# Attention: the last query block's exponentials turned by VectorE in 32 by 32 squares and moved by DMAs

## The chip, the cores and the metric

The kernel runs on one core of one Trainium2 chip. The metric is the device time of one execution in microseconds; the median of three runs stands for a kernel. Matrix products run on TensorE (PE), elementwise work and reductions on VectorE (DVE), exponentials and copies on ScalarE (ACT), the scaling of results on GpSimd (POOL), and SyncE (SP) issues most of the DMAs. SBUF has 128 partitions, and the matmul results go to PSUM.

## The reference

It is one block of a model: a modulated layer norm, causal attention with a low-rank key and value path, a residual, a second modulated layer norm, and a mixture of 8 experts (two for each token) with a residual. B = 4, T = 1024, C = 256, 16 heads of 64. The part that the change touches is

```python
kv = (x @ w_kv_down) @ w_kv_up
q = (x @ w_q).reshape(Bx, Tx, N_HEAD, HEAD_SIZE)
att = jnp.einsum('bqhd,bkhd->bhqk', q, k) * scale
att = jnp.where(causal, att, -jnp.inf)
att = jax.nn.softmax(att, axis=-1)
y = jnp.einsum('bhqk,bkhd->bqhd', att, v)
```

## The kernel before

An opening computes the norm, the latents and the values. Then comes attention (`attend`), the output projection with the routing (`after`), and the experts (`experts`). Everything is float32; the scores are taken in split float32r parts.

Attention works on 32 pairs n: a batch and two heads. A pair has 16 units u: query block i = u // 2 (128 queries, so i from 0 to 7) of head h = u % 2. Because of the causal mask unit u has i + 1 key blocks, so that units 14 and 15 have eight each. For each unit TensorE computes the scores with the queries on the partitions (`score`, L735), VectorE subtracts the mask and takes the row maximum (`maximum`, L857), and ScalarE takes the exponential into `prob[:, u % 4]` (`exponent`, L813). The product with the values needs the keys on the partitions, so TensorE transposes each 128 by 128 block of exponentials into PSUM (`turn`, L746), four blocks to a round, and ScalarE or VectorE copies the round to `probT` (`take`, L821 and L868). Then `values` (L761) multiplies the value blocks by `probT` for both heads of a query block, and VectorE copies the result to `yT` (`result`, L881). The sums of the exponentials are inverted, turned, and spread by DMAs (`spread_scales`, L672), and GpSimd multiplies them in and stores the pair (L704).

The order is written out by hand. Each engine has one in-order list, the function `body(n, k)` of that engine, once for each pair. TensorE's body (L776) goes through the units u = 0 to 15: the score of unit u, the transposes of unit u - 2, on odd u the values of an older query block, and at u = 0, 2, 5, 7 a projection of the queries or keys of pair n + 1. The tail of pair n - 1 thus lies in the body of pair n: transposes of unit 14 at u = 0, of unit 15 at u = 1, values of block 6 at u = 1, values of block 7 at u = 3. VectorE and ScalarE follow the same order. SyncE's body (L683) has these DMAs, in this order: the values of pair n + 1 (`load_values`, waits for the last values of pair n - 1), the weights of pair n + 2, the layout of queries and keys of pair n + 1 (`lay_out`, L651: twice 12 SBUF to SBUF moves of 64 partitions by 512 columns), and the scales of pair n - 1. Waits are on semaphores, and an instruction that waits holds up everything behind it on its engine. `both` (L614) runs the first two and the last two bodies written out and the rest in a loop. After the last pair, each engine finishes the tail of pair 31, with two tiles of the output projection (`early_tile`) between its parts on TensorE; SyncE has the loads for that stage (`early_loads`, L1043) there.

Of the kernel before, what the change touches and what calls it, by code (L numbers as in the profile page):

```python
# [28 lines left out]
P = 128  # L29
B, T, C = 4, 1024, 256  # L30
H, D = 16, 64
# [520 lines left out]
BLOCKS = [u // 2 + 1 for u in range(UNITS)]  # L552
ROUNDS = [(n + 3) // 4 for n in BLOCKS]
FIRST_ROUND = [sum(ROUNDS[:u]) for u in range(UNITS + 1)]
# [5 lines left out]
LAG = 2  # L560
VALUES_LAG = 2
PROJECT_AT = (0, 2, 5, 7)
SCALES_AT = 11


def attend(nc, sb, sem, mem, shared, wq, wku, v_d, y_d, r_d, hT, latT, ident, causal, early_loads, early_tile):
# [16 lines left out]
    yT = cut.take(2 * T).rearrange("p (k t) -> p k t", k=2)  # L583
    scales = cut.take(T)
    nmax = sb("a_nmax", [P, 2, UNITS], ctx=mem)
    rsum = sb("a_rsum", [P, 2, UNITS], ctx=mem)
# [22 lines left out]
    scales_in = sem("a_scales_in")  # L609
    scaled = sem("a_scaled")  # L610
    QK = 12 * DMA
    NA, ND = ACT_BEFORE[NR], DVE_BEFORE[NR]
# [26 lines left out]
    def sync(sp):  # L639
# [32 lines left out]
        def spread_scales(n):  # L672
# [5 lines left out]
            for h in range(2):  # L678
                rows = r_d[ds(n, 1), :, :].rearrange("a (i h) q -> a h i q", h=2)[:, h, :, :]
                sp.dma_start(scales[h * D:(h + 1) * D, :].rearrange("p (i q) -> p i q", q=P),  # L680
                             rows.broadcast_to([D, QT, P])).then_inc(scales_in, DMA)

        def body(n, k):  # L683
            if not is_last(n):
                load_values(n + 1, 1 - k)
            if not (isinstance(n, int) and n >= NP - 2):
                load_weights(n + 2, k)
            if not is_last(n):
                lay_out(n + 1, 1 - k, 0)
                lay_out(n + 1, 1 - k, 1)  # L690
            if not is_first(n):
                spread_scales(n - 1)

        load_weights(0, 0)
# [4 lines left out]
        both(sp, body)  # L699
        early_loads(sp)  # L700
        spread_scales(NP - 1)

# [9 lines left out]
    def tensor(pe):  # L712
# [33 lines left out]
        def turn(n, u):  # L746

            pe.wait_ge(exp_done, UNITS * n + u + 1)
            for r in range(ROUNDS[u]):
# [9 lines left out]
                mm.then_inc(t_done, 1)  # L759

        def values(n, k, i):  # L761

            if i == 0:
                pe.wait_ge(v_ready[k], DMA * (half(n, k) + 1))
            end = FIRST_ROUND[2 * i + 2]
            pe.wait_ge(pT_act, NA * n + ACT_BEFORE[end])
            need(pe, pT_dve, ND * n + DVE_BEFORE[end])
            need(pe, y_copied, QT * n + i)
            for j in range(i + 1):
                for h in range(2):  # L770
                    mm = pe.matmul(p_y[h * D:(h + 1) * D, 0:P], vals[:, k, j, h * D:(h + 1) * D],  # L771
                                   probT[:, i % 2, h, j, :], start=(j == 0), stop=(j == i),
                                   skip_group_check=True)
            mm.then_inc(pv_done, 1)

        def body(n, k):  # L776
            for u in range(UNITS):
                score(n, k, u)
                if u >= LAG:
                    turn(n, u - LAG)  # L780
                elif not is_first(n):
                    turn(n - 1, UNITS + u - LAG)
                if u % 2 == 1:
                    i = (u - 1 - LAG - VALUES_LAG) // 2
                    if i >= 0:
                        values(n, k, i)
                    elif not is_first(n):
                        values(n - 1, 1 - k, QT + i)
                if u in PROJECT_AT and not is_last(n):
                    project(n + 1, 1 - k, PROJECT_AT.index(u))  # L790
                if u == SCALES_AT and not is_first(n):
                    turn_scales(n - 1)
# [4 lines left out]
        early_tile(pe, 0)  # L797
        turn(NP - 1, UNITS - 2)
        values(NP - 1, 1, QT - 2)
        turn(NP - 1, UNITS - 1)  # L800
        pe.wait_ge(invT_copied, NP - 1)
        turn_scales(NP - 1)
        early_tile(pe, 1)
        values(NP - 1, 1, QT - 1)

    def scalar(act):
# [6 lines left out]
        def exponent(n, k, u):  # L813
            w = BLOCKS[u] * P
            act.wait_ge(max_done, UNITS * n + u + 1)

            need(act, t_done, NR * n + FIRST_ROUND[u - 3] if u >= 4 else NR * (n - 1) + FIRST_ROUND[UNITS + u - 3])
            act.activation(prob[:, u % 4, 0:w], scor[:, u % 2, 0:w], ACT.Exp, scale=-1.0,  # L818
# [15 lines left out]
        def body(n, k):  # L834
            for u in range(UNITS):
                if u >= LAG:
                    take(n, u - LAG)
                elif not is_first(n):
                    take(n - 1, UNITS + u - LAG)
                exponent(n, k, u)  # L840
# [5 lines left out]
        both(act, body)  # L846
        take(NP - 1, UNITS - 2)
        take(NP - 1, UNITS - 1)

    def vector(dve):  # L850
# [17 lines left out]
        def take(n, u):  # L868

            i, h = u // 2, u % 2  # L870
            for r in range(ROUNDS[u]):
                at = FIRST_ROUND[u] + r
                if not BY_DVE[at]:
# [5 lines left out]
                                p_t[:, (at % 2) * 512:(at % 2) * 512 + blocks * P]).then_inc(pT_dve, 1)  # L879

        def result(n, k, i):  # L881
            dve.wait_ge(pv_done, QT * n + i + 1)
# [15 lines left out]
        def body(n, k):  # L898
            for u in range(UNITS):
                if u % 2 == 0:  # L900
                    i = (u - 2 - LAG - VALUES_LAG) // 2
                    if i >= 0:
                        result(n, k, i)
                    elif not is_first(n):
                        result(n - 1, 1 - k, QT + i)
                maximum(n, k, u)
                if u >= LAG:
                    take(n, u - LAG)
                elif not is_first(n):
                    take(n - 1, UNITS + u - LAG)  # L910
                if u - 1 in PROJECT_AT and not is_last(n):
# [6 lines left out]
        for r in range(4):  # L918
            part_low(0, r)
        both(dve, body)  # L920
        invert(NP - 1, 1)
        result(NP - 1, 1, QT - 3)
        take(NP - 1, UNITS - 2)
        result(NP - 1, 1, QT - 2)
        take(NP - 1, UNITS - 1)
        keep_scales(NP - 1)
# [673 lines left out]
```

## Time and profile before

| | |
|---|---|
| median of 3 runs | 1916.53 us (1914.65 to 1918.57) |
| the profiled execution | 1914.28 us |
| its span | 1912.6 us |
| PE busy | 1804.8 us (94%) |
| DVE busy | 1095.2 us (57%) |
| ACT busy | 832.7 us (44%) |
| POOL busy | 420.8 us (22%) |
| transposes, L757 | 2304 matmuls, 336.4 us |
| values, L771 | 4608 matmuls, 308.1 us |
| layout moves, qk<-parts | 768 DMAs of 128 KB |

The span is the time from the first to the last instruction; the execution is a little longer. Busy times of different engines lie beside each other. Matmuls are pipelined, so their busy times overlap, and the time that a stretch of them holds TensorE is read from the start of one group to the start of the next. A DMA has two times: that for which its issuing instruction holds SyncE's queue (SPq rows), and that from issue to landing.

### The profile page before, as it was taken

What the parts mean: (1) busy time and instruction counts of PE and PEld (TensorE: products, weight loads), DVE (VectorE), ACT (ScalarE), POOL (GpSimd) and SP (SyncE); (2) the same over time, 40 slices, a digit from 0 to 9 for tenths busy, and PEclk for the clock granted to TensorE, in tenths of its full rate; (3) what the DMA queues carried; (4) which work ended last, traced back from release to release, by engine and by line L of the source; (5) the groups of instructions that cost most, each with busy time, mean ns of one, the idle gap of its engine ahead of it and who ended that gap; (6) DMA issues with size and microseconds to landing.
All of it is one profiled execution on the core that took longest, in us unless ns stands there. A gap on an engine that the chain in (4) does not pass through costs nothing. (4 is left out here: it accounts for less than half of the span.)

```text
span 1912.6 us, 46370 instructions
## 1 busy us (share of the span) xinstructions
PE 1804.8 (94%) x13484; PEld 1476.3 (77%) x13485; DVE 1095.2 (57%) x3467; ACT 832.7 (44%) x2023; POOL 420.8 (22%) x484
## 2 busy tenths in 40 slices
PE   6979999999999999999999998996199999999997
PEld 3438777777777777877777787885199999999997
DVE  4637676666666666767676663888333333333332
ACT  1336666666666666666666663232011111111111
POOL 1100101010101001010101011377434343443433
PEclk9989999999999999999999999998599999999999
DMA  4675565757565665656575754679567777777774
GB/s 151 249 211 131 143 164 131 175 128 170 139 159 139 158 151 148 159 138 162 133 173 128 171 136 144 215 235 324 178 181 197 194 202 195 196 201 192 201 195 117
DMA packets 240453, 330.56 MB, mean 173 GB/s; under 512 B 24256, under 2 KB 159276, under 8 KB 240272
## 3 DMA queue, kind: packets, MB, share of 16 engines
q1 hardware_dynamic: 213456, 279.54, 52.8%
q0 software_dynamic: 21312, 42.98, 11.5%
q10 hardware_dynamic: 5632, 7.40, 1.1%
q8 instruction: 25, 0.41, 0.1%
q14 instruction: 28, 0.23, 0.0%
HBM read 173.05 MB, written 57.03 MB: 120 GB/s over the span
## 5 line engine op out<-in xcount | busy, mean ns | idle before, releaser
L863 DVE CUSTOM_DVE_ANT_0 arena<-p_s,causal 128x640 f32<-128x640 f32 (+7 forms) x512 | 385.6, 753 | 302.7 <-issue 237.9
L742 PE MATMUL p_s<-qk 128*128 128x512 f32 (+2 forms) x1536 | 451.4, 403 | 0.9 <-DMA qk<-parts 0.9
L818 ACT ACTIVATE arena<-arena,a_nmax 128x640 f32<-128x640 f32 (+7 forms) x512 | 398.9, 779 | 59.3 <-DVE a_nmax L863 51.9
L742 PEld LDWEIGHTS p_s<-qk 128*128 128x128 f32 x1536 | 260.0, 189 | 110.9 <-issue 74.4
L757 PE MATMUL p_t<-ident,arena 128*128 128x128 f32 x2304 | 336.4, 273 | 0.1
L831 ACT COPY arena<-p_t 128x512 f32<-128x512 f32 (+3 forms) x448 | 191.5, 457 | 269.4 <-PE p_t L757 269.4
L771 PE MATMUL p_y<-arena 128*64 128x128 f32 x4608 | 308.1, 278 | 0.0
L707 POOL TENSOR_TENSOR arena<-arena 128x1024 f32<-128x1024 f32 x32 | 75.3, 2352 | 991.5 <-DMA arena<-row_scales 991.5
L757 PEld LDWEIGHTS p_t<-ident,arena 128*128 128x128 f32 x2304 | 272.5, 140 | 27.1 <-ACT arena L818 0.5
L1524 ACT ACTIVATE e_hT<-e_ph,channels 128x128 f32<-128x128 f32 x284 | 81.0, 368 | 467.8 <-PE e_ph L1484 467.8
L771 PEld LDWEIGHTS p_y<-arena 128*64 128x64 f32 x4608 | 246.3, 136 | 42.8 <-issue 42.2
L1484 PEld LDWEIGHTS e_ph<-e_xT,e_w 128*128 128x128 f32 x2272 | 266.7, 193 | 7.1 <-DVE e_xT L1537 2.3
L1484 PE MATMUL e_ph<-e_xT,e_w 128*128 128x128 f32 x2272 | 267.3, 276 | 3.0 <-DMA e_w<-in_L_ffn_W_dram 2.0
L1495 PE MATMUL e_po<-arena,e_hT 128*128 x1136 | 257.1, 379 | 1.4 <-DVE e_ys L1543 0.8
L1495 PEld LDWEIGHTS e_po<-arena,e_hT 128*128 128x128 f32 x1136 | 210.3, 190 | 27.7 <-issue 2.1
L1537 DVE TENSOR_SCALAR e_xT<-e_px,channels 128x128 f32<-128x128 f32 x142 | 51.8, 406 | 233.8 <-PE e_px L1473 233.8
L878 DVE COPY arena<-p_t 128x512 f32<-128x512 f32 (+1 forms) x320 | 178.5, 591 | 4.4 <-PE p_t L757 0.6
L1455 POOL DMA_INDIRECT out_dram<-e_yo,e_name x71 | 113.7, 1601 | 304.6 <-DVE e_yo L1549 304.6
L722 PE MATMUL p_p<-hT,a_wq 128*128 (+1 forms) x256 | 128.4, 625 | 7.8 <-DMA a_wk<-in_L_attn_w_kv_up_dram 6.4
L1120 PE MATMUL p_s<-again 128*128 128x256 f32 x512 | 117.6, 387 | 7.2 <-DMA again<-attended 7.2
L1120 PEld LDWEIGHTS p_s<-again 128*128 128x128 f32 x512 | 97.2, 193 | 20.3 <-issue 7.5
L885 DVE COPY arena<-p_y 128x128 f32<-128x128 f32 x256 | 73.5, 287 | 54.8 <-PE p_y L771 54.4
(155 smaller groups left out, 1486.7 us busy)
## 6 DMA issues: line engine op xcount, KB each, us to landing
qk<-parts SPq DMA_DIRECT2D x768, 128.0 KB, 2.9
e_w<-in_L_ffn_W_dram SPq DMA_DIRECT2D x71, 1024.0 KB, 8.4
values<-b_v SPq DMA_DIRECT2D x32, 512.0 KB, 2.9
arena<-values SPq DMA_DIRECT2D x32, 512.0 KB, 4.5
arena<-row_scales SPq DMA_DIRECT2D x64, 256.0 KB, 4.1
attended<-arena POOLq DMA_DIRECT2D x32, 512.0 KB, 2.9
again<-attended SPq DMA_DIRECT2D x16, 1024.0 KB, 6.0
e_xg<-expert_rows SPq DMA_DIRECT2D x71, 129.5 KB, 3.1
```

What stands on the lines that cost most here:

```text
L722: mm = pe.matmul(p_p[:, :], w_q[:, k, kc, :], hT[:, kc, ds(at, 512)], start=(kc == 0), stop=(kc == KC - 1))
L742: mm = pe.matmul(p_s[h][:, at:at + w], q_s[k][:, h, i * P:(i + 1) * P], keys[:, h, at:at + w], start=(part == 0), stop=(part == 1))
L757: mm = pe.transpose(p_t[:, (at % 2) * 512 + (j % 4) * P:(at % 2) * 512 + (j % 4 + 1) * P], prob[:, u % 4, j * P:(j + 1) * P], ident[:, :])
L771: mm = pe.matmul(p_y[h * D:(h + 1) * D, 0:P], vals[:, k, j, h * D:(h + 1) * D], probT[:, i % 2, h, j, :], start=(j == 0), stop=(j == i), s ...
L818: act.activation(prob[:, u % 4, 0:w], scor[:, u % 2, 0:w], ACT.Exp, scale=-1.0, bias=nmax[:, k, u:u + 1], accum_out=rsum[:, k, u:u + 1]).t ...
L831: act.copy(probT[:, i % 2, h, 4 * r:4 * r + blocks, :].rearrange("p j c -> p (j c)"), p_t[:, (at % 2) * 512:(at % 2) * 512 + blocks * P]). ...
L863: dve.tensor_tensor_reduce(out=scor[:, h, 0:w], in0=p_s[h][:, 0:w], in1=causal[:, T - w:T], scale=-SCALE, scalar=3e38, op0=ALU.add, op1=AL ...
L878: dve.tensor_copy(probT[:, i % 2, h, 4 * r:4 * r + blocks, :].rearrange("p j c -> p (j c)"), p_t[:, (at % 2) * 512:(at % 2) * 512 + blocks ...
L1120: mm = pe.matmul(p_o[g % 2][:, j * C:(j + 1) * C], y_t[:, j // 2, a, (j % 2) * P:(j % 2 + 1) * P], w_o[:, a, :], start=(a == 0), stop=(a = ...
L1455: pool.indirect_dma_start(outf[:, :], bass.IndirectOffsetOnAxis(ap=name[:, j % 4, 0:1].bitcast(U32), axis=0), yo[:, j % 2, :], None, bound ...
L1484: mm = pe.matmul(p_h[k][:, f * P:(f + 1) * P], w1_t[:, k, c, f * P:(f + 1) * P], xT[:, c, :], start=(c == 0), stop=(c == KC - 1))
L1495: mm = pe.matmul(p_o[:, 0:C], hT[:, k, f, :], w_all[:, ds(e, 1), f * C:(f + 1) * C].rearrange("p a n -> p (a n)"), start=(f == 0), stop=(f ...
```

## The change

Units 14 and 15 (the last query block) are no longer transposed by TensorE. VectorE turns each in 32 by 32 squares (`turn_squares`, two instructions of 512 columns for each unit), which leaves each square turned within its own quarter of the partitions. 16 DMAs for each unit (`move_squares`) then move the squares between the quarters into a new tile `spread`; each has 32 partitions by 256 columns. The source pieces lie in the upper halves of `prob` slots 0, 1 and 2 and of `scor`. TensorE's `last_values` reads `spread` with its columns in four runs of 32, and stands at u = 4 of the next pair's body, where the last values stood at u = 3; their `result` on VectorE comes at u = 5. It waits for the moves of both units. VectorE's squares of unit 14 come at the end of the pair's body, those of unit 15 at u = 0 of the next, behind the maximum. On SyncE the moves of unit 14 end the pair's body and those of unit 15 begin the next; the layout's first half now stands ahead of the values' load and its second half behind it. The copies of these two units from PSUM (two rounds by ScalarE, two by VectorE) are gone. After the last pair the moves stand behind `early_loads`.

```diff
--- before.py
+++ after.py
@@ -550,7 +550,8 @@
 
 UNITS = 2 * QT
 BLOCKS = [u // 2 + 1 for u in range(UNITS)]
-ROUNDS = [(n + 3) // 4 for n in BLOCKS]
+BY_BLOCKS = UNITS - 2
+ROUNDS = [(n + 3) // 4 if u < BY_BLOCKS else 0 for u, n in enumerate(BLOCKS)]
 FIRST_ROUND = [sum(ROUNDS[:u]) for u in range(UNITS + 1)]
 NR = FIRST_ROUND[UNITS]
 ROUND_OF = [(u, r) for u in range(UNITS) for r in range(ROUNDS[u])]
@@ -559,7 +560,10 @@
 ACT_BEFORE = [at - DVE_BEFORE[at] for at in range(NR + 1)]
 LAG = 2
 VALUES_LAG = 2
+SQ = 32
+QUADS = P // SQ
 PROJECT_AT = (0, 2, 5, 7)
+LAST_VALUES_AT = 4
 SCALES_AT = 11
 
 
@@ -582,6 +586,8 @@
     scor = cut.take(2 * T).rearrange("p (h t) -> p h t", h=2)
     yT = cut.take(2 * T).rearrange("p (k t) -> p k t", k=2)
     scales = cut.take(T)
+    spread = sb("a_spread", [P, 2, QUADS, QT, SQ], ctx=mem)
+    pieces = [[prob[:, 0, T // 2:], prob[:, 1, T // 2:]], [prob[:, 2, T // 2:], scor[:, 1, T // 2:]]]
     nmax = sb("a_nmax", [P, 2, UNITS], ctx=mem)
     rsum = sb("a_rsum", [P, 2, UNITS], ctx=mem)
     rinv = sb("a_rinv", [P, UNITS], ctx=mem)
@@ -608,6 +614,9 @@
     scales_out = sem("a_scales_out")
     scales_in = sem("a_scales_in")
     scaled = sem("a_scaled")
+    squares_done = sem("a_squares_done")
+    moved = [[sem(f"a_moved{k}{h}") for h in range(2)] for k in range(2)]
+    MOVES = QUADS * QUADS * DMA
     QK = 12 * DMA
     NA, ND = ACT_BEFORE[NR], DVE_BEFORE[NR]
 
@@ -680,16 +689,30 @@
                 sp.dma_start(scales[h * D:(h + 1) * D, :].rearrange("p (i q) -> p i q", q=P),
                              rows.broadcast_to([D, QT, P])).then_inc(scales_in, DMA)
 
+        def move_squares(n, k, h):
+
+            if is_last(n):
+                sp.wait_ge(pv_done, QT * n)
+            sp.wait_ge(squares_done, 4 * n + 2 * h + 2)
+            for b in range(QUADS):
+                for a in range(QUADS):
+                    sp.dma_start(spread[b * SQ:(b + 1) * SQ, h, a, :, :].rearrange("p j q -> p (j q)"),
+                                 pieces[h][b // 2][a * SQ:(a + 1) * SQ, (b % 2) * QT * SQ:(b % 2 + 1) * QT * SQ]
+                                 ).then_inc(moved[k][h], DMA)
+
         def body(n, k):
+            if not is_first(n):
+                move_squares(n - 1, 1 - k, 1)
             if not is_last(n):
+                lay_out(n + 1, 1 - k, 0)
                 load_values(n + 1, 1 - k)
+                lay_out(n + 1, 1 - k, 1)
             if not (isinstance(n, int) and n >= NP - 2):
                 load_weights(n + 2, k)
-            if not is_last(n):
-                lay_out(n + 1, 1 - k, 0)
-                lay_out(n + 1, 1 - k, 1)
             if not is_first(n):
                 spread_scales(n - 1)
+            if not is_last(n):
+                move_squares(n, k, 0)
 
         load_weights(0, 0)
         load_weights(1, 1)
@@ -698,6 +721,8 @@
         lay_out(0, 0, 1)
         both(sp, body)
         early_loads(sp)
+        move_squares(NP - 1, 1, 0)
+        move_squares(NP - 1, 1, 1)
         spread_scales(NP - 1)
 
     def gpsimd(pool):
@@ -758,6 +783,18 @@
                                       prob[:, u % 4, j * P:(j + 1) * P], ident[:, :])
                 mm.then_inc(t_done, 1)
 
+        def last_values(n, k):
+
+            for h in range(2):
+                pe.wait_ge(moved[k][h], MOVES * (half(n, k) + 1))
+            pe.wait_ge(y_copied, QT * n + QT - 1)
+            for j in range(QT):
+                for h in range(2):
+                    mm = pe.matmul(p_y[h * D:(h + 1) * D, 0:P].rearrange("p (a q) -> p a q", q=SQ),
+                                   vals[:, k, j, h * D:(h + 1) * D], spread[:, h, :, j, :],
+                                   start=(j == 0), stop=(j == QT - 1), skip_group_check=True)
+            mm.then_inc(pv_done, 1)
+
         def values(n, k, i):
 
             if i == 0:
@@ -778,14 +815,14 @@
                 score(n, k, u)
                 if u >= LAG:
                     turn(n, u - LAG)
-                elif not is_first(n):
-                    turn(n - 1, UNITS + u - LAG)
                 if u % 2 == 1:
                     i = (u - 1 - LAG - VALUES_LAG) // 2
                     if i >= 0:
                         values(n, k, i)
-                    elif not is_first(n):
-                        values(n - 1, 1 - k, QT + i)
+                    elif i == -2 and not is_first(n):
+                        values(n - 1, 1 - k, QT - 2)
+                if u == LAST_VALUES_AT and not is_first(n):
+                    last_values(n - 1, 1 - k)
                 if u in PROJECT_AT and not is_last(n):
                     project(n + 1, 1 - k, PROJECT_AT.index(u))
                 if u == SCALES_AT and not is_first(n):
@@ -795,13 +832,11 @@
             project(0, 0, r)
         both(pe, body)
         early_tile(pe, 0)
-        turn(NP - 1, UNITS - 2)
         values(NP - 1, 1, QT - 2)
-        turn(NP - 1, UNITS - 1)
         pe.wait_ge(invT_copied, NP - 1)
         turn_scales(NP - 1)
         early_tile(pe, 1)
-        values(NP - 1, 1, QT - 1)
+        last_values(NP - 1, 1)
 
     def scalar(act):
         def part_high(n, k, r):
@@ -814,7 +849,12 @@
             w = BLOCKS[u] * P
             act.wait_ge(max_done, UNITS * n + u + 1)
 
-            need(act, t_done, NR * n + FIRST_ROUND[u - 3] if u >= 4 else NR * (n - 1) + FIRST_ROUND[UNITS + u - 3])
+            if u >= 4:
+                act.wait_ge(t_done, NR * n + FIRST_ROUND[u - 3])
+            elif not is_first(n) and u < 2:
+                act.wait_ge(t_done, NR * (n - 1) + FIRST_ROUND[UNITS + u - 3])
+            elif not is_first(n):
+                act.wait_ge(squares_done, 4 * (n - 1) + 2 * (u - 1))
             act.activation(prob[:, u % 4, 0:w], scor[:, u % 2, 0:w], ACT.Exp, scale=-1.0,
                            bias=nmax[:, k, u:u + 1], accum_out=rsum[:, k, u:u + 1]).then_inc(exp_done, 1)
 
@@ -835,8 +875,6 @@
             for u in range(UNITS):
                 if u >= LAG:
                     take(n, u - LAG)
-                elif not is_first(n):
-                    take(n - 1, UNITS + u - LAG)
                 exponent(n, k, u)
                 if u in PROJECT_AT and not is_last(n):
                     part_high(n + 1, 1 - k, PROJECT_AT.index(u))
@@ -844,8 +882,6 @@
         for r in range(4):
             part_high(0, 0, r)
         both(act, body)
-        take(NP - 1, UNITS - 2)
-        take(NP - 1, UNITS - 1)
 
     def vector(dve):
         def part_low(n, r):
@@ -878,6 +914,18 @@
                 dve.tensor_copy(probT[:, i % 2, h, 4 * r:4 * r + blocks, :].rearrange("p j c -> p (j c)"),
                                 p_t[:, (at % 2) * 512:(at % 2) * 512 + blocks * P]).then_inc(pT_dve, 1)
 
+        def turn_squares(n, h):
+
+            dve.wait_ge(exp_done, UNITS * n + BY_BLOCKS + h + 1)
+            if h == 0:
+                dve.wait_ge(t_done, NR * (n + 1))
+            else:
+                dve.wait_ge(squares_done, 4 * n + 2)
+            squares = prob[:, (BY_BLOCKS + h) % 4, :].rearrange("p (j b c) -> p b j c", b=QUADS, c=SQ)
+            for s in range(2):
+                dve.transpose(pieces[h][s].rearrange("p (b j q) -> p b j q", b=2, q=SQ),
+                              squares[:, 2 * s:2 * s + 2, :, :]).then_inc(squares_done, 1)
+
         def result(n, k, i):
             dve.wait_ge(pv_done, QT * n + i + 1)
             if i == 0:
@@ -901,13 +949,17 @@
                     i = (u - 2 - LAG - VALUES_LAG) // 2
                     if i >= 0:
                         result(n, k, i)
-                    elif not is_first(n):
+                    elif i < -1 and not is_first(n):
                         result(n - 1, 1 - k, QT + i)
+                if u == LAST_VALUES_AT + 1 and not is_first(n):
+                    result(n - 1, 1 - k, QT - 1)
                 maximum(n, k, u)
                 if u >= LAG:
                     take(n, u - LAG)
-                elif not is_first(n):
-                    take(n - 1, UNITS + u - LAG)
+                if u == 0 and not is_first(n):
+                    turn_squares(n - 1, 1)
+                if u == UNITS - 1:
+                    turn_squares(n, 0)
                 if u - 1 in PROJECT_AT and not is_last(n):
                     part_low(n + 1, PROJECT_AT.index(u - 1))
                 if u == 3 and not is_first(n):
@@ -918,11 +970,10 @@
         for r in range(4):
             part_low(0, r)
         both(dve, body)
+        turn_squares(NP - 1, 1)
         invert(NP - 1, 1)
         result(NP - 1, 1, QT - 3)
-        take(NP - 1, UNITS - 2)
         result(NP - 1, 1, QT - 2)
-        take(NP - 1, UNITS - 1)
         keep_scales(NP - 1)
         result(NP - 1, 1, QT - 1)
 
```

## Rows read from the trace of the kernel before

**Rows 1.** Windows: stretch, us, busy of PE, PEld, DVE, ACT, POOL, PEclk, DMA share, GB/s.
```profile
119.30:119.90 0.60, 0.57 (x2) 0.30 (x2) 0.00 (x0) 0.00 (x0) 0.00 (x0) 1.00 0.00 0
188.50:190.00 1.50, 1.50 (x11) 1.19 (x9) 1.04 (x3) 1.50 (x3) 0.00 (x0) 1.00 0.00 0
598.00:611.00 13.00, 13.00 (x110) 10.52 (x110) 10.62 (x34) 9.50 (x21) 0.00 (x0) 1.00 0.97 210
616.66:649.36 32.70, 32.70 (x280) 25.62 (x278) 21.94 (x73) 21.17 (x51) 2.93 (x2) 1.00 0.63 152
1174.99:1179.60 4.61, 4.61 (x11) 3.72 (x12) 0.00 (x0) 0.00 (x0) 0.00 (x0) 0.50 1.03 365
```

**Rows 2.** Timeline of TensorE, one body: start us, us, engine, line, operation, count.
```profile
616.66 0.50 PE L742 MATMUL p_s<-qk 128*128 128x256 f32 x2
617.00 1.03 PE L757 MATMUL p_t<-ident,arena 128*128 128x128 f32 x8
617.87 1.88 PE L722 MATMUL p_p<-hT,a_wq 128*128 x4
...
619.83 1.04 PE L757 MATMUL p_t<-ident,arena 128*128 128x128 f32 x8
620.79 1.75 PE L771 MATMUL p_y<-arena 128*64 128x128 f32 x28
...
624.22 1.97 PE L771 MATMUL p_y<-arena 128*64 128x128 f32 x32
626.12 0.62 PE L742 MATMUL p_s<-qk 128*128 128x384 f32 x2
...
626.71 0.59 PE L742 MATMUL p_s<-qk 128*128 128x384 f32 x2
...
649.36 0.50 PE L742 MATMUL p_s<-qk 128*128 128x256 f32 x2
```

**Rows 3.** Timeline of VectorE at the body's start.
```profile
615.69 1.15 DVE L878 COPY arena<-p_t 128x512 f32<-128x512 f32 x2
616.77 0.29 DVE L885 COPY arena<-p_y 128x128 f32<-128x128 f32 x1
```

**Rows 4.** Timeline of SyncE's queue, one body.
```profile
626.51 0.40 SPq L649 DMA_DIRECT2D arena<-values  x1
...
628.22 15.40 SPq L656 DMA_DIRECT2D qk<-parts  x24
...
645.59 1.54 SPq L680 DMA_DIRECT2D arena<-row_scales  x2
```

**Rows 5.** Line 656, whole kernel, then 119.2:120.5: issue ns min/median/max, first and last start.
```profile
L656 SPq DMA_DIRECT2D qk<-parts x768: 467/597/1658, 119.3 to 1132.2; - x192
...
DMA to landing us min/median/max: 2.2/2.9/4.9
...
L656 SPq DMA_DIRECT2D qk<-parts x2: 571/577/583, 119.3 to 119.9; - x2
```

**Rows 6.** Lines 680 and 306, whole kernel: issue ns min/median/max.
```profile
L680 SPq DMA_DIRECT2D arena<-row_scales x64: 596/667/722, 188.5 to 1187.7; - x64
...
L306 SPq DMA_DIRECT2D values<-b_v x32: 332/332/402, 28.4 to 108.5; - x32
```

**Rows 7.** VectorE's groups by form: shape, count, busy us, mean ns, idle before.
```profile
L863 DVE CUSTOM_DVE_ANT_0 arena<-p_s,causal 128x512 f32<-128x512 f32 x64 | 43.9, 686 | 63.6 <-issue 56.5 <-PE p_s L742 7.0
...
L863 DVE CUSTOM_DVE_ANT_0 arena<-p_s,causal 128x256 f32<-128x256 f32 x64 | 26.8, 421 | 29.2 <-issue 21.9 <-PE p_s L742 1.9 <-ACT arena L818 1.6
```

**Rows 8.** Timeline of TensorE after the last pair.
```profile
1174.99 5.97 PE L1120 MATMUL p_s<-again 128*128 128x256 f32 x16 [7.17 <-DMA again<-attended]
...
1184.48 3.62 PE L1120 MATMUL p_s<-again 128*128 128x256 f32 x16
1188.03 1.97 PE L771 MATMUL p_y<-arena 128*64 128x128 f32 x32
```

**Rows 9.** Timeline of SyncE's queue after the last pair.
```profile
1172.13 1.96 SPq L1040 DMA_DIRECT2D hT<-mod_rows  x1
```

## The prediction, made before the change was run

> **What bounds the kernel now.** I read the windows of one steady pair first, then TensorE's timeline of it, then the queues that feed it. A pair (two heads, sixteen units) takes 32.70 us, from one first score to the next, and TensorE is busy for all of it [rows 1]. Attention is 32 such pairs, and what TensorE does in one is the price of one: VectorE (21.94 us) and ScalarE (21.17 us) have about a third free. In the timeline [rows 2] the work runs back to back: the 8 transposes of unit 14 of the pair before hold TensorE from 617.00 to 617.87, those of unit 15 from 619.83 to 620.79, and its last values (written as x32, two passes for each of 16 matmuls) from 624.22 to 626.12. TensorE waits for nobody here, so its order of work is the kernel's order. SyncE's queue is the other thing to read [rows 4]: 24 moves of the layout in 15.40 us, 0.642 us each, and a whole body's issues from 626.51 to 647.13, 20.6 of the 32.7 us, one short wait included. That queue hurts nobody now, since a layout is needed only a pair later.
>
> **The change part by part.** I sum for one pair, with the body's start (first score, 616.66) as zero, in the profiled execution (1914.3 us; the median of the runs is 1916.5, so 2.2 are added at the end).
>
> TensorE loses the 16 transposes: 0.87 + 0.96 = 1.83 us [rows 2]. The pair would be 32.70 - 1.83 = 30.87 us if nothing waited. ScalarE loses two copies and VectorE two; both have slack, so these are worth nothing.
>
> The last values move behind score 4 and transposes 2 of the next pair. TensorE reaches them at: start of score 4, 626.12 - 616.66 = 9.46; less the transposes, 1.83, less the last values, which stood ahead of it, 1.90; plus score 4 and transposes 2 (626.12 to 626.71), 0.59. That is 6.32 us after the body's start [rows 2]. Behind them lie 30.87 - 6.32 = 24.55 us, the last values included. I price these as before; that their moving operand is now four runs of 32 columns has no row, and were they twice as slow it would be 1.9 us a pair more.
>
> The last values now wait for 32 DMAs, so the question is when these land.
> - The squares of unit 14 come on VectorE behind the two copies of unit 13, which end as the next instruction starts, 616.77, so at 0.11 us [rows 3]. A transpose of 128x512 has no row. VectorE's pass over 512 columns took 686 ns, over 256 columns 421 ns [rows 7]; I take 0.69, between 0.42 (two elements a step) and 1.37 (twice the row). Two of them: squares ready at 1.49, and with 0.1 for the semaphore SyncE starts at 1.6 us. The squares of unit 15 (ready at about 3.6) are done long before SyncE comes to them.
> - SyncE issues 16 + 16 DMAs in a row, both sets on the one queue, the second set at the head of the next body. This is the number on which all hangs. A DMA of the layout holds the queue for 597 ns (467 at the least), SBUF to SBUF, 64 partitions by 2 KB [rows 5]. In the burst the DMA engines are 0.97 busy [rows 1], so this could be their pace and not the queue's. But the first two of the kernel, with a DMA share of 0.00, held the queue for 571 and 583 ns [rows 1, 5], and those of the scales into 64 partitions 596 to 722 ns, again with the engines empty at 188.5 [rows 1, 6]. So the queue itself takes this time. The cheapest issue of the kind that writes from 128 partitions took 332 ns [rows 6]. The new ones have 32 partitions by 1 KB. The nearest row is the layout's, same two ends and same two-level pattern; I take 0.555 for the instruction and 0.045 for the gap (0.642 - 0.597): 0.60 us each. Bounds: 0.332 + 0.045 = 0.377, and 0.667 + 0.045 = 0.712.
> - The last of the 32 is issued 31 x 0.60 = 18.6 us after the first and lands 2.2 us after its own start, the least for a layout DMA [rows 5]: 1.6 + 18.6 + 2.2 = 22.4 us.
>
> TensorE is there at 6.32 and waits until 22.4: a stall of 16.1 us in every pair, which nothing covers, since its queue is in order and scores, transposes and projections of the new pair stand behind. VectorE waits with it (result of the last block, then maximum 5), and ScalarE behind that.
>
> The clock comes on top. After 7.17 us without work at 1174.99 the next 16 matmuls of the projection took 5.97 us, with a granted clock of 0.50 (the 1.2 GHz level) up to 1179.6 [rows 1, 8]; the same 16 at the full clock took 3.62 us [rows 8]. So a resumption costs 2.35 us, and each pair would now have one. I take 2.35, between 1.2 and 3.5.
>
> Pair: 22.4 + 24.55 + 2.35 = 49.3 us, 16.6 more than 32.70. It stalls in 31 bodies (the second to the last): 31 x 16.6 = 515 us.
>
> SyncE's whole body would be 20.6 + 32 x 0.60 = 39.8 us, under 49.3, with the layout and the scales falling into the stall and the rest of the body, so 9.5 us are left to absorb the waits for projections and scales before the next squares. Layouts stay early. The values' load, moved between the two halves of the layout, waits for the late last values but is needed only a pair later: nothing.
>
> The end: the last pair's moves stand behind the early loads of the next stage, whose last issue ends at 1172.13 + 1.96 = 1174.1 [rows 9]; 18.6 + 2.2 later, at 1194.9, the last values can start, where they started at 1188.03 [rows 8]: 6.9 us late, and 2.35 for the clock, some 9 us. Bounds 0 and 12.
>
> Sum: 1914.3 + 515 + 9 = 2438, and against the median **2440 us**. The price of an issue weighs 31 x 31 = 961 us for each microsecond: a tenth of a microsecond is 96 us of the result.
>
> Two rules of the Trainium skill weigh against parts of this. On the squares, the row has only passes that don't turn anything, 686 ns for 512 columns [rows 7]. The Trainium skill, "VectorE: DVE Perf Modes", section "The three transpose paths", gives 311 ns for 128 columns in bf16; four of these would be an estimate of 1.24 us for one instruction here, and the result by it 2 x 0.55 x 31 = 34 us higher. The other is at the rival on the pace of the data.
>
> **The rivals.**
> 1. Cheap issues. The moves hold the queue like the store from 128 partitions, 0.377 us with the gap, or like half a layout DMA, 0.34 us. For it: issues differ by kind, from 332 to 722 ns [rows 5, 6], and 32 partitions have no row. Against: every issue into 64 partitions of SBUF stands near 0.6. The moves land at 1.6 + 11.7 + 2.2 = 15.5, the pair is 42.4 us, and the time 1914 + 31 x 9.7 + 4 + 2 = 2221 us.
> 2. The data's pace. The 0.97 in the burst is the true limit and the queue only passes it on. The 32 moves hold 1.05 MB, at 210 GB/s [rows 1] 5.0 us; landed at 8.8, a stall of 2.5 us, the pair 33.35: 1916.5 + 31 x 0.65 + 5 = 1942 us. Or the price goes with the bytes, a quarter of 0.597: 0.19 us with the gap, landed at 9.7, a pair of 34.2, 1966 us. Against: the 571 and 583 ns with idle DMA engines. The Trainium skill, "DMA: Bandwidth & Descriptors", section "Issuing engines are not separate DMA queues", says that the sequencer's time to start a DMA is usually small relative to the DMA; by that rule this rival would hold, and the rows with an empty DMA side speak against it here.
> 3. The other side: faster. The moves are handed over faster than 0.14 us each. Then 1.6 + 31 x 0.14 + 2.2 = 8.1, the stall of 1.8 eats the 1.83 gained, and below that the change gains; under 0.08 us all is covered and the 1.83 us come in 31 times, 1916.5 - 57 = 1860 us. No issue in the rows read is under 332 ns, so this takes a queue that behaves as in none of them.
> 4. SyncE's queue itself. If the issues cost 0.71 (the scales' price) and the second layout half, the weights and the scales bunch behind late projections, the first moves start after the squares: the moves land at 25.8, the pair is 52.7, plus a microsecond or two of lateness: 2540 to 2600 us.
>
> **How the numbers follow.** My forecast (a price of 0.50 to 0.66 us, with the bounds of squares and clock: 2330 to 2510) has 0.68; rival 1 has 0.18; rival 2 has 0.06; rival 3 has 0.03; rival 4 has 0.05. The range leaves out rivals 2, 3 and 4 and the low edge of rival 1: 2210 to 2520. Faster by over 0.2% (what a measurement here can tell from no change) is rival 3 alone, 0.03; within 0.2% 0.01, the strip around its turning point; slower 0.96.
>
> **What would show it.** In the profile after: the wait of the last values for the moves should be the longest of TensorE, about 16 us, 31 times; the granted clock should fall to half in every pair, where it now holds 1.00; VectorE's squares should show 0.69 us; an issue of a move 0.55 us; L757 should count 56 transposes a pair. If the issues last 0.35 us and the pair is 42 us, the step on the price was wrong, and the mechanism right. If TensorE does not stall and the pair is near 31 us, the whole reading of the queue was wrong. If the pair is longer than 50 us with issues of 0.55 us, either the moves start late on SyncE or the last values read their scattered columns slowly, and the timeline of both engines tells which.

## The result

The changed kernel takes 2476.3 us in the median of four runs (2474.7 to 2480.3) against 1917.4 us: the ratio is 1.292, with a 95% interval of 1.290 to 1.294. Forecast were 2440 us, in a range of 2210 to 2520. The profiled execution has a span of 2475.1 us, 562.5 more than before.

The profile after. First the page: busy time of two engines, and the clock and DMA lines of its forty slices.

```profile
span 2475.1 us, 45964 instructions
...
PE 1822.2 (74%) x12972; PEld 1481.4 (60%) x12973; DVE 1125.0 (45%) x3531; ACT 800.5 (32%) x1959; POOL 421.1 (17%) x484
...
PEclk9987887788778887788778877887997799999999
DMA  4655544554445444554455444553578577777775
...
L793 PE MATMUL p_y<-a_spread,arena 128*64 128x128 f32 x1024 | 115.3, 417 | 543.6 <-issue 543.6
```

TensorE has 512 instructions fewer and yet is busy for 17 us longer, with a span that grew by 562: it works no more, it waits, and part of its work runs at the lower clock. The last line names the place: 543.6 us of idle time stand before the last values (L793), in 32 waits. The reason is called "issue" because the profile puts the wait down to no engine; the wait is on the moves' semaphores. The clock line has sevens and eights throughout attention now; it was

```profile
PEclk9989999999999999999999999998599999999999
```

One body on TensorE, to be read beside [rows 2]:

```profile
714.97 0.51 PE L767 MATMUL p_s<-qk 128*128 128x256 f32 x2
715.31 1.88 PE L747 MATMUL p_p<-hT,a_wq 128*128 x4
...
721.04 0.38 PE L782 MATMUL p_t<-ident,arena 128*128 128x128 f32 x2
738.76 3.68 PE L793 MATMUL p_y<-a_spread,arena 128*64 128x128 f32 x32 [17.33 <-issue]
742.37 0.90 PE L767 MATMUL p_s<-qk 128*128 128x384 f32 x2
...
765.32 0.51 PE L767 MATMUL p_s<-qk 128*128 128x256 f32 x2
```

The first score is followed at once by the projection (715.31), since the 8 transposes are gone. TensorE is ready for the last values at about 721.4, waits 17.33 us, and a body takes 765.32 - 714.97 = 50.35 us in place of 32.70 [rows 1]. The same body on VectorE and on SyncE's queue, to be read beside [rows 3, 4]:

```profile
715.07 1.29 DVE L926 STREAM_TRANSPOSE arena<-arena 128x512 f32<-128x512 f32 x2
...
716.68 1.30 DVE L926 STREAM_TRANSPOSE arena<-arena 128x512 f32<-128x512 f32 x2
...
709.53 1.54 SPq L689 DMA_DIRECT2D arena<-row_scales  x2
716.39 20.99 SPq L699 DMA_DIRECT2D a_spread<-arena  x32
737.53 7.57 SPq L665 DMA_DIRECT2D qk<-parts  x12
```

The squares of unit 14 are done at 715.07 + 1.29 = 716.36, and SyncE, idle since 711.07, starts at 716.39. It is busy with the 32 moves until 737.38, and TensorE goes on 1.4 us after that. What the clock and the DMA engines do in these stretches stands in the windows (stretch, us, busy of each engine, granted clock, DMA share, GB/s), and the price of an issue in the line's own view:

```profile
721.40:738.76 17.36, 0.03 (x2) 0.03 (x1) 1.17 (x5) 0.53 (x2) 0.00 (x0) 0.63 0.21 50
738.76:742.37 3.61, 3.61 (x32) 3.28 (x32) 0.00 (x0) 0.00 (x0) 0.00 (x0) 0.50 0.93 205
742.37:765.00 22.63, 22.63 (x179) 17.84 (x179) 16.22 (x50) 15.85 (x35) 0.00 (x0) 0.99 0.69 161
...
L699 SPq DMA_DIRECT2D a_spread<-arena x1024: 507/591/1422, 163.0 to 1746.9; - x171
...
DMA to landing us min/median/max: 1.7/1.8/6.7
```

While TensorE stands still, the other engines have next to nothing to do (VectorE 1.17 us, ScalarE 0.53 us) and the DMA engines are 0.21 busy, at 50 GB/s: nothing is short but the queue that hands the moves out, one every 0.656 us (20.99 / 32), 591 ns of each in the instruction itself. The granted clock of 0.63 is a mean: the stall begins at 1.00 and ends at 0.50. Behind the stall the last values take 3.61 us at a granted clock of 0.50, where the same number took 1.90 before [rows 2]. Over the kernel the body takes 50.4 us in the mean; 31 x (50.4 - 32.7) = 549 and 9 at the end make 558 of the 562.

### The profile page after: what moved, and what is told of

Read it like the earlier page. It is cut to its first block and busy times, and to the rows that moved or that the text cites. A ratio compares the mean times of both kernels' runs of the same rounds, so it can differ in the third digit from the quotient of the medians.

```text
span 2475.1 us, 45964 instructions
## 1 busy us (share of the span) xinstructions
PE 1822.2 (74%) x12972; PEld 1481.4 (60%) x12973; DVE 1125.0 (45%) x3531; ACT 800.5 (32%) x1959; POOL 421.1 (17%) x484
## 5 line engine op out<-in xcount | busy, mean ns | idle before, releaser
L793 PE MATMUL p_y<-a_spread,arena 128*64 128x128 f32 x1024 | 115.3, 417 | 543.6 <-issue 543.6
L767 PE MATMUL p_s<-qk 128*128 128x512 f32 (+2 forms) x1536 | 457.3, 409 | 0.2 <-DVE a_nmax L899 0.2
L793 PEld LDWEIGHTS p_y<-a_spread,arena 128*64 128x64 f32 x1024 | 104.5, 224 | 550.5 <-issue 550.5
L871 ACT COPY arena<-p_t 128x512 f32<-128x512 f32 (+3 forms) x384 | 157.7, 437 | 786.8 <-PE p_y L793 633.3
L767 PEld LDWEIGHTS p_s<-qk 128*128 128x128 f32 x1536 | 265.1, 193 | 115.4 <-issue 78.7
L782 PE MATMUL p_t<-ident,arena 128*128 128x128 f32 x1792 | 274.5, 276 | 0.0
L808 PE MATMUL p_y<-arena 128*64 128x128 f32 x3584 | 248.8, 281 | 1.1 <-DVE arena L933 1.1
L782 PEld LDWEIGHTS p_t<-ident,arena 128*128 128x128 f32 x1792 | 218.2, 142 | 28.1 <-ACT arena L858 0.7
L808 PEld LDWEIGHTS p_y<-arena 128*64 128x64 f32 x3584 | 192.7, 138 | 40.6 <-issue 35.9
L914 DVE COPY arena<-p_t 128x512 f32<-128x512 f32 (+3 forms) x256 | 137.3, 567 | 0.0
```

Of the source, the lines that this page charges most:

```text
L767: mm = pe.matmul(p_s[h][:, at:at + w], q_s[k][:, h, i * P:(i + 1) * P], keys[:, h, at:at + w], start=(part == 0), stop=(part == 1))
L782: mm = pe.transpose(p_t[:, (at % 2) * 512 + (j % 4) * P:(at % 2) * 512 + (j % 4 + 1) * P], prob[:, u % 4, j * P:(j + 1) * P], ident[:, :])
L793: mm = pe.matmul(p_y[h * D:(h + 1) * D, 0:P].rearrange("p (a q) -> p a q", q=SQ), vals[:, k, j, h * D:(h + 1) * D], spread[:, h, :, j, :], ...
L871: act.copy(probT[:, i % 2, h, 4 * r:4 * r + blocks, :].rearrange("p j c -> p (j c)"), p_t[:, (at % 2) * 512:(at % 2) * 512 + blocks * P]). ...
L914: dve.tensor_copy(probT[:, i % 2, h, 4 * r:4 * r + blocks, :].rearrange("p j c -> p (j c)"), p_t[:, (at % 2) * 512:(at % 2) * 512 + blocks ...
```

## The experiments

Two theories stood against each other. A: the moves cost the time for which their issues hold the queue, whatever they carry, and a pair is their landing plus what stands behind the wait. B: the pace of the data sets it. The first four kernels below tell them apart and price the rest. The edits are against the changed kernel. Each time is that of one run, except for the last two kernels (medians of six and of five runs, within 0.7% of each other); where an experiment is said to change something, the change is 2.5% or more.

**Half the bytes, the same count.**

```diff
-                    sp.dma_start(spread[b * SQ:(b + 1) * SQ, h, a, :, :]...
-                                 pieces[h][b // 2][a * SQ:(a + 1) * SQ, ... QT * SQ wide]
+                    sp.dma_start(spread[b * SQ:(b + 1) * SQ, h, a, 0:4, :]...
+                                 pieces[h][b // 2][a * SQ:(a + 1) * SQ, ... 4 * SQ wide]
```

> Each of the 32 moves of a pair carries half its columns (128 of 256, 16 KB in place of 32); the count of DMAs, their order and all waits stay. Left out: half of each square row, which keeps the zeros that the tile is set to once. Theory A (the price of a move is the time its issue holds SyncE's queue, whatever its bytes): nothing moves, 2476 us within 15, issue still 0.59 us, pair 50.3 us. Theory B (the pace of the data sets it): the 21 us of the moves shrink toward half, pair about 40 us, 2150 us.

Measured: 2470.0 us (the kernel before on the same chip 1915.2). The view of the moves' line:

```profile
L699 SPq DMA_DIRECT2D a_spread<-arena x1024: 507/591/1502, 161.5 to 1739.0; - x171
```

The same 591 ns for half the bytes, and the same time. B falls.

**The same bytes, half the count.**

```diff
-                for a in range(QUADS):
-                    sp.dma_start(spread[b * SQ:(b + 1) * SQ, h, a, :, :]...
-                                 pieces[h][b // 2][a * SQ:(a + 1) * SQ, ... half the columns]
+                for a in range(2):
+                    sp.dma_start(spread[b * SQ:(b + 1) * SQ, h, 2 * a:2 * a + 2, :, :]...
+                                 pieces[h][b // 2][a * SQ:(a + 1) * SQ, :]
```

> The same bytes in half the DMAs: 8 moves for a unit, each of 32 partitions by 512 columns. Left out: the right places; the squares of two quarters go where those of the other two belong. Theory A (count of issues): 16 x 0.63 to 0.656 = 10.1 to 10.5 us less in a pair, which still stalls some 7 us and still loses the clock: pair 40 us, 2155 us (2140 to 2180). Theory B (bytes): 2476 us unchanged.

Measured: 2164.7 us. The moves' line, and the timelines of SyncE and TensorE in a body:

```profile
L699 SPq DMA_DIRECT2D a_spread<-arena x512: 507/591/1147, 162.8 to 1433.1; - x171
...
731.75 10.49 SPq L699 DMA_DIRECT2D a_spread<-arena  x16
...
743.77 3.25 PE L793 MATMUL p_y<-a_spread,arena 128*64 128x128 f32 x32 [6.99 <-issue]
```

Each issue carries 64 KB now and takes 591 ns as before; the moves shrink from 20.99 to 10.49 us, the stall in this body from 17.33 to 6.99 us, and the kernel by 312 us, inside the range of A. The bodies take 40.6 us in the mean in place of 50.4, which makes 304 us; the rest is at the end, where the wait falls from 9.33 to 1.35 us and the last values behind it take 1.97 us at a granted clock of 1.00 in place of 3.68.

**No moves at all.** The calls of `move_squares` and the two waits on `moved` are deleted, and the tile is set to zero once.

> No move at all and no wait for one; the last values read a tile set to zero once. Left out: the moves, so the last query block's result. It shows what the rest of the change is worth: 16 transposes less and the squares on VectorE. Theory A (all the loss is the wait for the moves and the clock after it): TensorE never stalls, a pair is 30.9 us, 1917 - 57 = 1860 us, last values 1.9 us at the full clock. Rival (the four runs of 32 columns are read slowly): the last values take 3.6 us at the full clock as they do now, pair 32.6 us, 1913 us.

Measured: 1863.8 us. The bodies take 30.97 us, and in TensorE's timeline the last values stand with no wait before them:

```profile
725.07 1.97 PE L785 MATMUL p_y<-a_spread,arena 128*64 128x128 f32 x32
```

This is the time that they took before from `probT` [rows 2], so the columns in four runs of 32 cost nothing, and the 3.61 us in the changed kernel are the clock's. It is also what the change is worth without its wait: 51 us less than the 1915.2 of the kernel before on that chip.

**Two queues.** The moves of the second unit go to GpSimd, behind one small GpSimd instruction of 0.20 us that the expectation leaves out.

```diff
             if not is_first(n):
-                move_squares(n - 1, 1 - k, 1)
...
     def gpsimd(pool):
         def body(n, k):
+            move_by(pool, n, k, 1)
             pool.wait_ge(y_copied, QT * (n + 1))
```

> The 16 moves of the second unit are issued by GpSimd's queue, beside SyncE's 16 of the first; nothing else changes. Theory A (each queue's own issue time): SyncE's land at 1.4 + 15 x 0.65 + 1.8 = 13 us after the body's start, GpSimd's start at 3.2 and, at 0.6 to 1.0 us each, land at 15 to 21 us in place of 23.8: pair 41.5 to 47.7 us, 2200 to 2390 us. Rival (issues of both queues are served by one maker of descriptors, or the DMA engines set the pace): the moves land at 23.8 as before, 2476 us.

Measured: 2153.0 us, better than the range of theory A. The two queues issue beside each other:

```profile
725.44 10.43 SPq L658 DMA_DIRECT2D a_spread<-arena  x16
...
727.83 7.88 POOL L658 DMA_DIRECT2D a_spread<-arena  x16
...
737.26 3.68 PE L797 MATMUL p_y<-a_spread,arena 128*64 128x128 f32 x32 [6.79 <-DMA a_spread<-arena]
```

GpSimd needs 0.49 us for one, less than the 0.6 that I had set as its least, and both sets are out by 735.9. The same bytes, handed out from two queues, take away 10 us of the stall. The rival of one common maker of descriptors falls.

**What the price hangs on.** Each move over 128 partitions by 64 columns in place of 32 by 256.

```diff
+                    c = (b * QUADS + a) % 8
-                    sp.dma_start(spread[b * SQ:(b + 1) * SQ, h, a, :, :]...
+                    sp.dma_start(spread[:, h, a, 2 * b:2 * b + 2, :]...
-                                 pieces[h][b // 2][a * SQ:(a + 1) * SQ, ...]
+                                 pieces[h][b // 2][:, c * 2 * SQ:(c + 1) * 2 * SQ]
```

> The same 32 moves of 32 KB in a pair, but each over all 128 partitions by 64 columns in place of 32 partitions by 256. Left out: the quarter changes, so the squares stand in wrong places. It asks what an issue's price hangs on. If it is the kind (SBUF to SBUF): 0.59 us, 2476 us unchanged. If it is that fewer than 128 partitions are taken (the store from 128 partitions held the queue 0.332 us): 0.35 to 0.4 us, the moves 6 to 7.5 us shorter, pair 43 to 44 us, 2240 to 2290 us.

Measured: 2482.7 us, and

```profile
L700 SPq DMA_DIRECT2D a_spread<-arena x1024: 464/601/2081, 161.3 to 1752.5; - x171
```

So it is not the number of partitions: SBUF to SBUF costs about 0.6 us with 32, 64 or 128 partitions and with 16 to 128 KB. What made the store of [rows 6] cheap, at 0.332 us, is not settled by this; the stores to HBM further down cost 0.44 and 0.59 us.

**The place of the wait.** The last values at u = 8 in place of u = 4, with semaphores of their own. The load of the values, which waits for them, now stands behind both halves of the layout on SyncE; the expectation leaves this out.

```diff
-LAST_VALUES_AT = 4
+LAST_VALUES_AT = 8
...
+            if u == QT and not is_first(n):
+                for c in range(2):
+                    act.wait_ge(moved[1 - k][c], MOVES * (half(n - 1, 1 - k) + 1))
```

> The last values stand at u = 8 of the next pair in place of u = 4, with semaphores of their own; the 32 moves stay as they are, and the exponential of unit 8 waits for them since it overwrites their source. Theory A (the moves land 23.8 us after the body's start whatever TensorE does; a pair is 23.8 plus what stands behind the wait): 7.2 us of work (626.71 to 633.93 in the timeline of before) move ahead of the wait, pair 50.35 - 7.2 = 43.1 us, 2250 us. SyncE's body of 41.7 us and its waits just fit in. Rival (SyncE's queue itself becomes the bound, its moves start late because layout and scales bunch): pair 45 to 48 us, 2300 to 2400 us.

Measured: 2269.4 us; the bodies take 43.5 us, where theory A said 43.1:

```profile
730.66 1.56 SPq L692 DMA_DIRECT2D arena<-row_scales  x2
732.59 21.11 SPq L701 DMA_DIRECT2D a_spread<-arena  x32
...
755.22 3.68 PE L796 MATMUL p_y<-a_spread,arena 128*64 128x128 f32 x32 [9.04 <-DMA a_spread<-arena]
```

The last values begin 24.05 us after the body's start (731.17), as late as ever, but more work stands ahead of the wait. It also shows the next limit: before these moves SyncE had been idle for 0.37 us alone (from 732.22, the end of the scales). A still later place was not tried with the 32 moves. As an estimate, it can gain little: a body's other issues take 20.6 us [rows 4] and the moves 21.1, together 41.7 us on the one queue, against the 43.5 measured here and the 32.7 of the kernel before.

**Another way for the squares, same place.** Three stores of the turned pieces to HBM, and eight loads that pick the quarters, in place of 32 moves. The stores of both units stand at the head of the next body, the loads behind them, and the load of the values behind the layout and the weights.

```diff
-        def move_squares(n, k, h): ...
+        def store_squares(n, h):
+            sp.wait_ge(squares_done, 4 * n + 2 * h + 2)
+            (h = 0: one DMA sq_d[0] <- prob[:, 0:2, T // 2:]; h = 1: two, from pieces[1][s])
+        def load_squares(n, k):
+            sp.wait_ge(stored, 3 * DMA * (n + 1))
+            for h in range(2):
+                for b in range(QUADS):
+                    sp.dma_start(spread[b * SQ:(b + 1) * SQ, h, :, :, :].rearrange("p a j q -> p a (j q)"),
+                                 sq_d[h, :, b * QT * SQ:(b + 1) * QT * SQ].rearrange("(a r) c -> r a c", r=SQ)
+                                 ).then_inc(moved[k][h], DMA)
```

> The way by HBM alone: 3 stores and 8 loads in a pair, loads right behind the stores, and the last values stay at u = 4 as in the changed kernel. All is computed. Theory A (a pair is the landing of the squares plus the 26.5 us behind the wait): squares of the second unit ready 3.3 us after the body's start, stores out by 4.3, landed by about 7.5, 8 loads at 0.46 us issued by 11.2, landed at 13.5 to 14: a stall of some 7.5 us, pair 40 to 40.5 us, 2150 to 2170 us. Rival (with 11 DMAs in place of 32 the wait is as good as gone, and the place of the last values mattered little): under 2000 us.

Measured: 2174.8 us. The stall is 7.36 us, as expected; the bodies take 40.9 us in place of 40 to 40.5. In the same body on SyncE and TensorE:

```profile
731.08 0.59 SPq L701 DMA_DIRECT2D squares<-arena  x1
732.70 0.84 SPq L704 DMA_DIRECT2D squares<-arena  x2
735.59 4.19 SPq L712 DMA_DIRECT2D a_spread<-squares  x8
...
743.48 3.68 PE L810 MATMUL p_y<-a_spread,arena 128*64 128x128 f32 x32 [7.36 <-DMA a_spread<-squares]
```

A load into 32 partitions from HBM holds the queue for some 0.48 us in this burst. The issues take 5.6 us in all, but the round trip (a store's landing, then a load's) brings the squares 12.4 us after the first store's issue, and TensorE is there earlier. Fewer issues alone don't do it. The two kinds of stores, over the whole kernel:

```profile
L701 SPq DMA_DIRECT2D squares<-arena x32: 567/586/602, 159.6 to 1427.4; - x32
...
L704 SPq DMA_DIRECT2D squares<-arena x64: 333/437/834, 161.2 to 1428.9; - x64
```

Both read 128 partitions. The first takes two runs of 512 columns from each partition and costs as much as a move from SBUF to SBUF; the second takes one. A store to HBM is thus not cheap in itself. What an issue's price hangs on, beyond their number, stays open.

**Both.** The way by HBM, and the last values at u = 12, where the loads are issued behind the first half of the layout (and the load of the values behind the weights). The exponential of unit 8 and the maximum of unit 9 wait for the stores, since they overwrite the pieces.

> The squares change quarters by way of HBM: 3 stores from 128 partitions and 8 loads of 128 KB in a pair in place of 32 moves, and the last values stand at u = 12. All is computed. Theory A (the loss was the queue's time for 32 issues and where the wait stood): SyncE's body is 20.6 + 3 x 0.38 + 8 x 0.4 to 0.6 = 25 to 27 us; the loads are issued by 17 us and land by 20 to 21 us after the body's start, where TensorE comes to the last values at about 20.5; no stall or one under 1 us, pair 30.9 to 31.5 us: 1860 to 1880 us, 2 to 3% faster than before. Rival (the wait comes back: the round trip by HBM lands behind 24 us): pair 34 to 36 us, 1960 to 2020 us.

Measured: 1906.2 us against 1916.4, a ratio of 0.995 (0.993 to 0.998). It missed the range of theory A by 26 us, though the stall at the last values was gone from the bodies. The waits of VectorE name a new one (engine, line, whom it waited for, us in total, times, longest):

```profile
DVE arena L961 <- DMA attended<-arena: 73.2, 28, 5.5
```

L961 is the copy of a pair's first result. Its buffer comes free when GpSimd's store of the pair two before has landed, and this had not moved earlier while the body ahead of it had lost 3.7 us of work (1.83 for the transposes and 1.90 for the last values).

**Both, with the scales earlier.**

```diff
-SCALES_AT = 11
+SCALES_AT = 9
...
+            if not is_first(n):
+                store_scales(n - 1)
             if not (isinstance(n, int) and n >= NP - 2):
                 load_weights(n + 2, k)
+            if not is_first(n):
+                place_scales(n - 1)
             if not is_last(n):
                 load_values(n + 1, 1 - k)
-            if not is_first(n):
-                spread_scales(n - 1)
```

> The way by HBM with the last values at u = 12, and the scales of the pair before turned at u = 9 in place of 11, their store ahead of the weights and their spreading ahead of the values' load. All is computed. In the run before, every second pair lost about 1 us: the first result of a pair waited for GpSimd's store of the pair two before (81 us on VectorE), since the scales came late. Theory: this wait goes, all pairs take 31.4 us, and 15 x 1 to 1.3 us come off: 1880 to 1895 us, 1 to 2% under the kernel before. Rival (the small losses come from traffic on the DMA engines, busy to 0.86, and stay): 1900 to 1910 us.

Measured: 1881.5 us against 1917.1, a ratio of 0.980 (0.979 to 0.982), faster than both kernels. The window of a body, and the last values at its two ends in TensorE's timeline:

```profile
717.44:748.90 31.46, 31.29 (x262) 23.83 (x261) 22.79 (x75) 20.04 (x49) 2.94 (x2) 1.00 0.89 223
...
717.44 1.97 PE L820 MATMUL p_y<-a_spread,arena 128*64 128x128 f32 x32
748.90 1.97 PE L820 MATMUL p_y<-a_spread,arena 128*64 128x128 f32 x32
```

A body takes 31.5 us, with no stall and the clock at 1.00. The wait for GpSimd's store has shrunk but is not gone. The same view as above (both are of 200 to 1100 us) has

```profile
DVE arena L970 <- DMA attended<-arena: 28.5, 27, 1.9
```

From the first body's last values to the last body's the mean body went from 32.1 to 31.5 us. That is 19 of the 25 us between the two kernels; the rest lies ahead of these bodies and behind them. The turning of the scales and the order on SyncE were changed together, so no run says what either is worth. Half a microsecond is still missing to the 30.97 us of the kernel without moves. The DMA engines are 0.89 busy in place of 0.63 [rows 1], but whether that traffic, what is left of the wait for the store or the small waits of ScalarE for VectorE cost it was not tried.

## Why the prediction was right

The mechanism was as forecast: an in-order TensorE waits in every pair for moves that SyncE's queue hands out one by one. Point by point:

- **The transposes, 1.83 us.** Held: without moves a body takes 30.97 us, where 30.87 were worked out.
- **TensorE at the last values after 6.32 us.** Measured 721.4 - 714.97 = 6.4.
- **The squares, 0.69 us each.** The 128 transposes took 666 to 711 ns, 685 in the median, and SyncE started at 1.42 us (1.6 forecast). A pass that turns squares costs what the pass in [rows 7] costs. The Trainium skill, "VectorE: DVE Perf Modes", section "The three transpose paths", led to an estimate of 1.24 us; the measurement decides for 0.685.
- **The price of an issue, 0.60 us.** This was the term that was sized too small, and it carries the whole of the 36 us by which the result lies over the forecast, and more. I had taken 0.555 for the instruction, since 32 partitions looked smaller than the 64 of [rows 5]. It is 591, the layout's own figure, and with the gaps, and a few issues in each run that take longer (up to 1.42 us), the 32 come to 20.99 us, 0.656 each. Over 31 steps this is 1.7 us in a pair, and 54 us in 31 pairs. The earlier start, the quicker landing and the cheaper clock gave some 20 us of it back, so that the number is nearer than its largest term by luck. The allowance for 32 partitions rested on no row, and the wide moves show that it had no ground.
- **The landing, 2.2 us.** It took 1.8 in the median. From the body's start the last values could begin at 23.8 us, where 22.4 were forecast.
- **The clock, 2.35 us.** Behind the wait 26.56 us passed (738.76 to 765.32), where 24.55 lie at the full clock: 2.0 us. As in [rows 8], the level of 1.2 GHz outlasted the resumption.
- **The end, 9 us.** From the first early tile's predecessor (the values of block 5) to the end of the last values TensorE took 32.7 us in place of 23.6: 9.1. The wait is there in the timeline, 9.33 us, and behind it the same slow 3.6 us.

Rival 1, the cheap issue, falls with the 591 ns. Rival 2, the pace of the data, falls with the two halves. The rule beside rival 2 (the Trainium skill, "DMA: Bandwidth & Descriptors", section "Issuing engines are not separate DMA queues": starting a DMA on the sequencer usually takes little beside the DMA) does not fit this kernel: an issue holds the queue for 0.591 us, a third of the 1.8 us to landing, and a row of 32 of them is all queue. Rival 3 asked for issues under 0.14 us, and nothing came near. Rival 4, SyncE's queue itself, had no place in the changed kernel: in the body shown the queue was idle for 5.3 us before the moves (711.07 to 716.39). It came up as soon as the last values moved back, with 0.37 us left.

The counted sum ran in pairs of 49.3 us, and they took 50.4: 31 x 1.1 = 34 of the 36 us.

## What to carry to other kernels

Price a step that is made of many small DMAs by its issues, one after the other on their queue, before looking at bytes or at the share of busy DMA engines; then ask how far from the producer the consumer stands, and count the queue's whole body against the period. A wait placed in an in-order engine cost its full length in every body here, 17.3 us, and 2.0 us of lower clock on top. Of the cures tried, neither was enough alone: fewer issues (2174.8 us) and a later consumer (2269.4 us, with all 32 moves) both lose to the kernel before, and together they win. Two queues and a later consumer were not tried together. When a period shrinks, look for what was just in time: here the landing of a store two pairs back; getting the scales, which that store waits for, out earlier came with 25 us less.

## What the runs showed of the hardware that was not expected

- The time for which an issue from SBUF to SBUF holds SyncE's queue is nearly flat: 591 ns for 16, 32 and 64 KB in 32 partitions, 601 ns for 32 KB in 128 partitions, 597 ns for the layout's 128 KB in 64 [rows 5].
- A store from 128 partitions to HBM held the queue for 437 ns in the median with one run in each partition and for 586 ns with two.
- GpSimd's queue was held for 0.49 us by the same move, less than SyncE's in the same kernel (0.59).
- In the changed kernel a transpose of squares by VectorE is as fast as the masking pass over as many columns: 685 against 686 ns [rows 7].
